# Attention and ternary feed-forward on one core: slots of two stack loads and of one input pair

## The diff under test

`STACK_AT` now begins the stack of tile 2 in slot 20 (28 before) and that of tile 3 in slot 36 (41 before). The inputs of the second pair (tiles 4 and 5) are loaded in slot 5 (1 before), their mean is taken in slot 13 (11 before), their norm in slot 15 (12 before). Nothing is added or removed.

```diff
-MEAN_AT = [11, 36]
-NORM_AT = [2, 12, 39]
+MEAN_AT = [13, 36]
+NORM_AT = [2, 15, 39]
-LOAD_AT = [0, 1, 29]
+LOAD_AT = [0, 5, 29]
-STACK_AT = [2, 28, 41, 45, 64, 81, 96]
+STACK_AT = [2, 20, 36, 45, 64, 81, 96]
```

## The computation

```python
qk = einsum('bhdq,bhdl->bhql', qh, kh) * scale          # contraction over 8 rows
ret = einsum('bhql,bhdl->bhdq', softmax(qk), vh)        # vh is the context again
x = x + tanh(g_xattn) * gamma * ret
h = silu(bit_linear(ln(x), w_gate)) * bit_linear(ln(x), w_up)
x = x + tanh(g_ffn) * bit_linear(rms_norm(h, ln_weight), w_down)
```

## The kernel as it stood

| | |
|---|---|
| median of 3 runs | 206.98 us (203.08 to 208.40) |
| profiled execution | 205.35 us, of it span 203.6 us |
| mean granted TensorE clock | 0.905 |
| PE busy | 147.4 us (72%) |
| DVE busy | 161.3 us (79%) |
| ACT busy | 121.9 us (60%) |
| POOL busy | 140.2 us (69%) |
| DMA | 25.31 MB, mean 124 GB/s |

### Profiler output for the unedited kernel

The page is one execution under the profiler, slowest core; times in us unless marked ns, Lnnn a source line. Parts: engine busy times, 40 slices in busy tenths (PEclk is TensorE's granted clock), DMA queues, the critical chain, the costliest instruction groups (busy, mean ns, idle before and its releaser), DMA issues.

```text
span 203.6 us, 3854 instructions
## 1 busy us (share of the span) xinstructions
PE 147.4 (72%) x1263; PEld 83.9 (41%) x1270; DVE 161.3 (79%) x292; ACT 121.9 (60%) x245; POOL 140.2 (69%) x263
## 2 busy tenths in 40 slices
PE   0008549929699679969878898999899898619443
PEld 0005227525344346535434455564554555304122
DVE  6977996726997489969969887999866767988971
ACT  4413107826638277587768777979887965263730
POOL 6885579432647879778999787889887986861010
PEclk9999955996969889999999999999999999985855
DMA  4697952997488541677153135212120000000001
GB/s 132 184 274 219 280 150 71 287 311 267 148 253 289 181 139 56 171 239 218 32 191 126 56 66 220 68 43 69 32 56 2 3 26 0 30 2 26 2 13 38
DMA packets 19936, 25.31 MB, mean 124 GB/s; under 512 B 4146, under 2 KB 17202, under 8 KB 18514
## 3 DMA queue, kind: packets, MB, share of 16 engines
q1 hardware_dynamic: 19172, 20.80, 33.7%
q10 hardware_dynamic: 744, 4.26, 6.1%
HBM read 17.93 MB, written 6.91 MB: 122 GB/s over the span
## 4 chain that ended last, share of the span: by engine, by line
POOL 34%; DMA 20%; PE 15%; DVE 10%; issue 9%; SPq 5%; ACT 5%; POOLq 0%; ACTq 0%; DVEq 0%
DMA ks<-scr_k 5%; POOL wf L634 5%; DMA scr_o<-osb 4%; DMA scr_q<-qp 3%; PE ob L1333 3%; POOL vw L550 3%; DVE mx L975 3%; PE sr L1407 3%; PE sr L1373 2%; PE sr L1319 2%; DMA qs<-mp 2%; DMA vt<-in_vt 2%; POOL wf L647 2%; POOL wf L662 2%; POOL wf L664 2%
## 5 line engine op out<-in xcount | busy, mean ns | idle before, releaser
L975 DVE TENSOR_REDUCE mx<-sr 128x2 f32<-128x512 f32 x128 | 81.9, 679 | 18.2 <-PE sr L1299 17.8
L757 ACT ACTIVATE pr<-sr 128x512 f32<-128x512 f32 x128 | 70.8, 595 | 19.2 <-PE sr L1319 18.3
L1299 PE MATMUL sr<-ks,qs 128*128 128x256 bf16 x256 | 52.9, 306 | 24.2 <-DMA qs<-scr_q 16.0
L1319 PE MATMUL sr<-qs,ks 128*128 128x256 bf16 x256 | 51.2, 287 | 6.2 <-DVE mx L975 3.8
L1299 PEld LDWEIGHTS sr<-ks,qs 128*128 128x128 bf16 x256 | 24.3, 109 | 44.4 <-issue 20.5
L1333 PE MATMUL ob<-pr,vw 128*32 128x256 f32 x512 | 36.4, 404 | 1.0 <-ACT osb L773 0.8
L1319 PEld LDWEIGHTS sr<-qs,ks 128*128 128x128 bf16 x256 | 23.0, 102 | 16.7 <-DVE mx L975 5.8
L1333 PEld LDWEIGHTS ob<-pr,vw 128*32 128x32 f32 x512 | 13.9, 112 | 13.9 <-ACT pr L757 4.8
L1373 PE MATMUL sr<-wt,xt 128*128 128x512 bf16 x57 | 16.4, 415 | 1.0 <-DVE xt L1150 0.4
L797 ACT ACTIVATE kh<-sr,ghs 128x512 f32<-128x512 f32 x16 | 11.0, 687 | 9.0 <-PE sr L1373 8.8
L634 POOL TENSOR_TENSOR wf<-wf,lnw 128x1024 f32<-128x1024 f32 x6 | 14.2, 2359 | 1.4 <-DVE wf L1066 1.4
(11 more groups left out here) (123 smaller groups left out, 239.3 us busy)
## 6 DMA issues: line engine op xcount, KB each, us to landing
qs<-scr_q SPq DMA_DIRECT2D x7, 576.0 KB
ks<-scr_k SPq DMA_DIRECT2D x7, 576.0 KB
scr_k<-kp SPq DMA_DIRECT2D x8, 192.0 KB, 3.3
scr_q<-qp SPq DMA_DIRECT2D x8, 192.0 KB, 4.2
scr_o<-osb SPq DMA_DIRECT2D x12, 128.0 KB, 4.1
scr_k<-kp SPq DMA_DIRECT2D x8, 128.0 KB, 4.3
wf<-in_wg ACTq DMA_DIRECT2D x1, 1024.0 KB, 10.9
wf<-in_wu ACTq DMA_DIRECT2D x1, 1024.0 KB, 5.7
```

The source lines that it names most:

```text
L757: nc.scalar.activation(pr[:, b % PR_BUFS, m % 4, :], bank("score", m)[:, :], ACT.Exp, scale=float(DH) ** -0.5).then_inc(exp_done, 1)
L975: nc.vector.tensor_reduce(mx[:, h % 2, 2 * at:2 * at + 2], bank("max", n)[:, :].rearrange("p (c n) -> p c n", c=KC), axis=AX.X, op=ALU.max ...
L1299: mm = nc.tensor.matmul(bank("max", n)[:, c * COLS:(c + 1) * COLS], qs[:, t % STACKS, at:at + P], ks[:, t % STACKS, u * COLS:(u + 1) * COL ...
L1319: mm = nc.tensor.matmul(bank("score", m)[:, c * COLS:(c + 1) * COLS], ks[:, t % STACKS, at:at + P], qs[:, t % STACKS, u * COLS:(u + 1) * C ...
```

## On the chip

New time over old: 0.987, so faster.

The changed kernel took 202.63 us (median of 20 runs, 200.04 to 206.75), the kernel before 205.76 (20 runs, 202.10 to 208.40): a ratio of 0.987, 95% interval 0.983 to 0.991. That is a gain of some 2.7 us where 6.0 were forecast, and within the 2% that count as the same. On two further chips the same kernel had 0.994 (0.988 to 0.999) and 0.998 (0.992 to 1.004), so its gain lies between nothing and 1.7%. The medians hold all executions, the ratios only those within 1.5% of the fastest of their kernel, so that the two can differ by up to 2 us; where they do, the text gives both.

A forecast was written before the change was run, and what follows sets the result against it. The prediction took PE's 3.88 us wait for the late third stack as the largest stop. 0.9 + 3.9 + 1.2 - 0.3 + 0.3 = 6.0 us gave 199.35 or 201.0, forecast as 200.0 us, range 196.8 to 204.8.

The forecast's parts named there:

- the stop of slot 32: PE's wait of 3.88 us at 44.45 us for the third stack's `ks`; issuing it earlier was to gain 3.9 us.
- faster than 2% (0.61): Chance given to a measured gain above about 2% (4.1 us), beside 0.30 for the same and 0.09 for slower.
- the gain of 0.9 for the inputs: Tile 1's stack and `vt` land 1.8 us earlier, so PE's turn at 30.43 us comes 0.9 us earlier.
- the third group's shift rows: Issued behind the third stack and wanted in slot 28 at 36.9 us; taken as in time, no loss in the sum.
- the fourth stack's 0.3: Loss of 0.3 us in slot 44, the fifth group's shift rows leaving behind the fourth stack's issues; bounds 0 and 4.5.
- the clock's tail: After the stop, slots 32 to 37 ran at granted clock 0.50; without it 3.9 instead of 5.14 us, gain 1.2.
- what follows it: First attention sums' write no longer right behind a stack, so the sixth group's shift rows come sooner; gain 0.3 us.
- The rival: Late fifth-group shift rows, or second-pair inputs landing at 27.5, give the gain back: 203.6 or 201.7 us; chance 0.24.
- At an undisturbed stack (36.9 above) they are in time: With the third stack landing at 36.9 us, the third group's shift rows would not stop PE in slot 28.
- The slower rival: Third group's shift rows behind the third stack stop PE 6.2 us in slot 28: 206.8, up to 209 us; chance 0.11.
- The rule against the change: A queue's descriptors go in ring order, so shift rows of 4 KB can't pass the 1152 KB stack ahead of them.
- what is gained at slot 44 is carried to the end: Later work is set by slots and semaphores, so the gain at slot 44 lasts unless a transfer holds it.

The follow-up runs named there:

- third_alone: The kernel before with only the third stack moved, to slot 20 from 28; 200.93 us, ratio 0.985.
- third_only_again: The kernel before with only the third stack moved to slot 20, run again on another chip; 199.35 us, ratio 0.983.
- thin fourth stack: The whole change with the fourth stack loading a sixteenth of its columns: 201.52 us, 0.986; with the inputs in their old slots too: 199.59 us, 0.983.
- after: The profiled execution of the whole change, 201.3 us, set against the profiled 205.35 us of the kernel before.
- whole_same_chip: The whole change unaltered, run on another chip as yardstick for the thin fourth stack; 202.96 us, 0.998 of the kernel before.
- whole_again: The whole change unaltered, run again on another chip as a yardstick; 203.05 us, 0.994 of the kernel before.
- third_own_queue: The kernel before with the third stack in slot 20 and the third group's shift rows issued by ACT on its own queue; 199.25 us, ratio 0.967.
- filled_stop: The kernel before with 30 extra products put into PE's stop in slot 32; 203.80 us, ratio 0.987.
- load_back: The whole change with the second pair's inputs loaded in slot 1 again, mean and norm left in 13 and 15; 203.32 us, ratio 0.986.
- whole_third_rows: The whole change with the third group's shift rows issued by ACT on its own queue; 203.64 us, 0.995 of the kernel before.
- fifth_own_queue: The whole change with the fifth group's shift rows issued by ACT on its own queue; 202.66 us, 0.988 of the kernel before.
- fourth_alone: The kernel before with only the fourth stack moved, to slot 36 from 41; 206.00 us, ratio 1.012.

## Review

### Why the prediction was wrong

The mechanism stood: the third stack begun in slot 20 takes the stop of slot 32 away, and that is the whole gain. Of the forecast 6.0 us 2.7 came, though the range held the measured 202.6; faster than 2% (0.61) did not come, the same (0.30) did. Two terms failed: the gain of 0.9 for the inputs, and the third group's shift rows, which the sum put at nothing; the fourth stack's 0.3 was too small besides.

In the profiled pair the sum can be followed slot by slot. Up to slot 32, the stop left out, 0.9 us were to be gained (44.45 - 3.88 - 0.9 = 39.7); slot 32 came at 42.02, so 1.45 were lost. The stop of 3.88 us went, as forecast. Slots 32 to 37 gained 1.58 instead of 1.2. Together that is 4.01 at slot 37, where 6.0 were forecast. By ratio (and, where they differ much, by medians) the parts are, in us:

| term | forecast | measured |
|---|---|---|
| third stack and the clock's tail | +3.9 + 1.2 | third_alone +3.1 (+4.6), third_only_again +3.5 (+5.8) |
| inputs of the second pair | +0.9 | alone 0.0; on both stacks +0.2 (-1.2); with a thin fourth stack -0.7 (-1.9); no ratio clear of noise |
| fourth stack with what follows it | -0.3 + 0.3 | alone -2.5 (-0.5); on the third -0.6, within noise; its bytes -2.4 (-1.4) |
| sum | 6.0 | 2.7 by the ratio, 4.05 between the profiled pair |

**The inputs: the step that failed first** is "512 KB less stand before the stack in the queue. At the 290 GB/s of a full window that is 1.8 us". The queue was little of what the stack waited for. SP holds it back until the parts of tile 1 are in DRAM, and these, issued at 10.58, landed 7.07 us later (6.92 before). Most of the 512 KB had travelled in that wait; they landed at 19.8 and 21.0 us. Taken out of it, they left the DMA engines at a share of 0.18 from 16 to 18 us and 0.20 from 18 to 20; in the kernel before those windows show 0.83 and 0.60. From the issue of the keys to slot 16 it was 25.43 - 18.48 = 6.95 us instead of 7.61, so 0.66 shorter, not 1.8; the keys went out 0.30 later, and slot 16 gained 0.36. `vt` landed 0.14 us earlier, not 1.8. The inputs themselves took 7.00 us from 19.83: between the 5.5 and 8.0 that the prediction named, too late for the 25.2 that it needed, and the turn came 0.71 us later instead of 0.9 earlier. The rival had this case; the choice of the gain over it rested on the wrong premise that less was queued ahead: the stack and `vt`, 1280 KB, had gone out right before.

**The third group's shift rows: not costed in the sum.** "At an undisturbed stack (36.9 above) they are in time" failed: in the profile of after they landed 6.94 us after their issue and PE waited 1.68 us in slot 28. The turn of slot 28 had stood at 37.46 there, 0.13 ahead of the kernel before; with this wait the second pass came 1.61 behind it. So the lateness of the inputs reached PE by this way: the parts were late, and the stack left at 29.98 instead of 28.4. The slower rival had named this wait, with 6.2 us; it came with a quarter of that, because the stack did not take the 11.06 us of the earlier trace rows. Other executions of the whole change have less of it (0.63 in whole_same_chip, none in whole_again). The rule against the change, that the rows can't pass what stands ahead on their queue, is not what the runs show: on ACT's queue they were as late (third_own_queue).

**The clock's tail: right in kind, a little too small.** Slots 32 to 37 took 45.58 - 42.02 = 3.56 us, against 5.14 before: 1.58 gained where 1.2 was forecast, since the prediction took 0.78 us a slot for a stretch that runs at 0.71. filled_stop shows the tail by itself: its slots 32 to 37 take 1.4 us less by DVE's starts.

**The fourth stack: the mis-sized term.** The 0.3 rested on the write of 7.80 us and on "that write shared the DMA engines with parts issued behind it, which the shift rows need not". The rows took 8.33 us and PE stood 1.38 of them; slots 37 to 44 lost 4.01 - 2.26 = 1.75 us of the gain. (The clock at 0.50 in 52 to 54 us adds little to it: PE would have waited for DVE at the fifth group's turn, 1.32 us in third_alone, and in after it comes there at 54.90 without a wait.) What the step missed is wider than the ring: with the third stack in slot 20, 1152 KB more between 45 and 55 us make something late, the rows (after, load_back, whole_third_rows) or the second weight and the value chunk (fifth_own_queue, whole_again). Only taking the bytes away brought the 12.2 us back. The Trainium skill, page "DMA: Bandwidth & Descriptors", section "Queues, rings and completion order", says that a DMA engine takes turns between the queues that have work for it. The traces agree in part: the second weight on ACT's queue took 8.3 to 10.8 us with the fourth stack on SP's beside it, and 8.0 to 8.6 in the kernels with the third stack in slot 20 and the fourth in slot 41.

**What follows** was right in kind: slot 52's rows were waited for 0.61 us, against 1.8. But "what is gained at slot 44 is carried to the end" held in the profile of after by luck: there the 1.75 us lost by slot 44 came back in POOL's pause of 1.45, while whole_again, 5.25 us ahead of the kernel before in slot 37, ends 2.4 ahead, and fourth_alone lost what it had won at the wait for rows in slot 60.

A version that beats both kernels comes out of it: early_values, 198.80 us, which keeps the third stack in slot 20 alone, sends its group's rows by another queue and loads the first value chunk earlier; how much each of the three brings was not separated.

### To carry to other kernels

Moving a transfer out of the way helps only if what stood behind it waited for the queue; look at what the issuing engine waits for ahead of the next issue, and whether the DMA engines are idle in that time, for then the transfer had travelled nearly free. A load begun earlier is a load put among other ones: list by name what is under way in its new stretch and who waits for each, and check by thinning its bytes, since taking one such wait away only passes the loss on to the next. A queue of its own did not help a small write on which TensorE waits, as long as the large load was under way; look for a stretch where little travels.

### What the runs showed of the hardware

- Pairs of shift rows, 4 KB each, issued behind 1152 KB on one queue, landed 6.94 and 8.33 us after the second's issue (after). On a queue of their own beside such a load it was 6.02 us (whole_third_rows), with no large load under way 1.7 us (the kernel before, third group).
- The 192 KB of one tile's parts took 6.92 us to land with 512 KB issued behind them (before) and 7.07 us without (after).
- One weight load of 1024 KB took 5.7 us in the kernel before, 8.6 in third_only_again and 10.8 in fifth_own_queue, by what went beside it.
- Whether a stop of PE costs clock is not read from its length. In load_back waits of 1.32 and 1.18 us within 1.4 us were followed by a window at 0.50; the one of 1.32 us alone (third_alone) and that of 1.68 us (after, slot 28) were not. A wait of 1.83 us for DVE's work of slot 40 was followed by 0.50 in after (50.65 us) and by 1.00 in third_alone (48.55 us); in the kernel before one of 1.67 us at this place was followed by 0.50. What tells these apart was not settled.
